# Segment maxima with part seams worked out once, and node blocks at every second group

**Profile.** One profiled execution on the slowest core, in us unless ns is written; L12 is line 12 of the kernel. 1 busy time (PEld: TensorE's weight loads), 2 busy tenths in 40 slices (PEclk: granted clock), 3 DMA queues, 4 the chain that ended last, 5 costly groups with the idle time before them and its releaser, 6 DMA issues. The chain is left out here.

```text
span 1577.2 us, 30720 instructions
## 1 busy us (share of the span) xinstructions
PE 1257.3 (80%) x8201; PEld 1039.5 (66%) x8202; DVE 1119.3 (71%) x3030; ACT 660.0 (42%) x1684; POOL 901.6 (57%) x883
## 2 busy tenths in 40 slices
PE   5688888888666660689898989898988997498998
PEld 4556656657666650578786877777777776276876
DVE  8645545546444442278888888888888988787994
ACT  0111111111111110677676767677767774143332
POOL 0277667677777775767676767777777762000000
PEclk9955555556566655899999999999999999699999
DMA  9100000010000001545454544545454544401002
GB/s 305 22 26 22 22 27 23 23 28 14 9 9 9 8 9 16 146 111 140 111 134 121 129 125 121 133 114 140 110 141 108 143 111 63 141 1 43 0 0 82
DMA packets 112385, 119.81 MB, mean 76 GB/s; under 512 B 68839, under 2 KB 89399, under 8 KB 112055
## 3 DMA queue, kind: packets, MB, share of 16 engines
q0 software_dynamic: 39168, 86.26, 21.1%
q1 hardware_dynamic: 69406, 28.71, 7.5%
q10 hardware_dynamic: 3736, 4.06, 0.8%
HBM read 101.68 MB, written 17.23 MB: 75 GB/s over the span
## 5 line engine op out<-in xcount | busy, mean ns | idle before, releaser
L759 POOL DMA_INDIRECT kv<-kv_rows,rec x416 | 456.2, 1097 | 125.4 <-issue 121.9
L394 POOL DMA_INDIRECT edge_records<-record,slot x392 | 399.9, 1020 | 157.6 <-issue 147.2
L1053 PE MATMUL ps_z<-weighted,onehot 128*128 128x272 f32 x832 | 223.1, 405 | 2.4 <-DVE acc L985 2.3
L985 DVE TENSOR_TENSOR acc<-acc,ps_z 128x272 f32 x416 | 179.8, 432 | 61.1 <-DVE acc L985 27.6
L544 PEld LDWEIGHTS ps_a<-running,low_rows 128*128 128x128 f32 x784 | 150.8, 290 | 105.9 <-issue 64.2
L544 PE MATMUL ps_a<-running,low_rows 128*128 128x25 f32 x784 | 147.8, 348 | 75.7 <-ACT low_rows L411 75.7
L1053 PEld LDWEIGHTS ps_z<-weighted,onehot 128*128 128x128 f32 x832 | 148.0, 194 | 35.5 <-DVE acc L985 11.2
L1094 PE MATMUL ps_k<-kv,ident 128*128 128x128 f32 x832 | 157.6, 311 | 0.0
L1133 PE MATMUL ps_q<-q_sb,node_rows 128*128 x832 | 153.7, 306 | 0.0
L1133 PEld LDWEIGHTS ps_q<-q_sb,node_rows 128*128 128x128 f32 x832 | 127.4, 193 | 13.3
L1094 PEld LDWEIGHTS ps_k<-kv,ident 128*128 128x128 f32 x832 | 132.6, 201 | 4.6
(11 more groups left out here) (207 smaller groups left out, 2582.2 us busy)
## 6 DMA issues: line engine op xcount, KB each, us to landing
kv<-kv_rows,rec POOLq DMA_INDIRECT x416, 3.3
edge_records<-record,slot POOLq DMA_INDIRECT x392, 2.1
kv_rows<-kv_out SPq DMA_DIRECT2D x25, 192.0 KB, 1.9
edge_records<-empty SPq DMA_DIRECT2D x16, 286.0 KB, 10.9
rec<-edge_records SPq DMA_DIRECT2D x26, 176.0 KB, 3.7
x_sb<-in_x_dram ACTq DMA_DIRECT2D x1, 3072.0 KB
attr_sb<-in_edge_attr_dram SPq DMA_DIRECT2D x1, 2646.0 KB
x_again<-in_x_dram SPq DMA_DIRECT2D x4, 640.0 KB, 4.5
```

The costliest lines, as they stand in the source:

```text
L394: nc.gpsimd.indirect_dma_start(out=records, out_offset=bass.IndirectOffsetOnAxis(ap=slot[:, u, k:k + 1], axis=0), in_=record[:, u, k, :], ...
L759: nc.gpsimd.indirect_dma_start(out=kv[:, u, t, :], out_offset=None, in_=kv_rows, in_offset=bass.IndirectOffsetOnAxis(ap=rec[:, u, t, DST:D ...
L985: nc.vector.tensor_tensor(a, a, P_z[k][0:BN, 0:ACCW], ALU.add).then_inc(added, 1)
L1053: nc.tensor.matmul(P_z[k][0:BN, 0:ACCW], onehot[:, pz, bz * BATCH + k], weighted[:, bz % 2, k].rearrange("p h d -> p (h d)"), start=True, ...
```

**Starting point.**

| | before |
|---|---|
| median of 3 runs | 1581.99 us (1581.25 to 1585.24) |
| profiled execution's own time | 1579.0 us |
| its span | 1577.2 us |
| busy over the span: PE, DVE, ACT, POOL | 1257.3, 1119.3, 660.0, 901.6 us |
| mean granted TensorE clock | 0.825 |

**Computes.**

```python
# 3125 nodes of 256 features; 50000 edges (src, dst), sorted by dst
edge_index = jnp.stack([src, dst]); s, t = edge_index
xn = layernorm(x)
q, k, v = split(xn @ Wqkv + bqkv)                 # 16 heads: 8, 8 and 16 wide
qe = q[s] * SCALE + (edge_attr @ Wq_rpe + bq_rpe)
ke = k[t] + (edge_attr @ Wk_rpe + bk_rpe)
compat = einsum('ehd,ehd->eh', qe, ke)
m = segment_max(compat, s)
ex = exp(compat - m[s]); attn = ex / (segment_sum(ex, s)[s] + EPS)
x = x + segment_sum(v[t] * attn, s)               # attention over edges
x = x + ffn(layernorm(x))                         # the top 1561 rows by a router get the feed-forward
```

**Patch.** Node blocks are done in groups 0, 2, 4, ... 48 instead of groups 0 to 24. In `attend` scores are negated (minima instead of maxima). Which sources stand at the two ends of each of the 208 parts is read from DRAM once, and the penalties of all seams are put in a table of 16 partitions. PE makes the differences of neighbouring sources by a matmul in place of a transpose, and ACT scales them on the copy out of PSUM. The chain from part to part runs as scans of 8 elements on 16 partitions (one for each head); a matmul brings the ends there and another the carries back. Sizes, tiles and the order of the other work stay.

```diff
-        PAIRS_N = (GROUPS - 1) // 2
-        WITH_NODES = NB - 1
 
         def steps(eng, step):
-            step(0, 0, node=True)
-            step(1, 1, node=True)
-            with eng.Fori(0, WITH_NODES // 2 - 1) as t:
-                for u in range(2):
-                    step(t * 2 + (u + 2), u, node=True)
-            step(WITH_NODES, 0, node=True)
-            with eng.Fori(0, (GROUPS - NB - 2) // 2) as t:
-                for u in range(2):
-                    step(t * 2 + (u + NB), (u + NB) % 2)
-            for n in range(GROUPS - 2, GROUPS):
-                step(n, n % 2)
+            step(0, 0, node=0)
+            step(1, 1)
+            with eng.Fori(0, NB - 2) as t:
+                step(t * 2 + 2, 0, node=t + 1)
+                step(t * 2 + 3, 1)
+            step(GROUPS - 1, 0, node=NB - 1)
...
-            def step(n, u, node=False):
+            def step(n, u, node=None):
                 sp.wait_ge(scattered[u], (n - u) * (8 * HALF) + 16 * HALF)
                 sp.sem_inc(records_free, 1)
-                if node:
-                    sp.wait_ge(kv_ready, n + 1)
-                    sp.dma_start(kv_rows[bass.ds(n * BN, BN), :], kv_out[:]).then_inc(kv_stored, 16)
-                    sp.wait_ge(kv_stored, n * 16 + 16)
+                if node is not None:
+                    sp.wait_ge(kv_ready, node + 1)
+                    sp.dma_start(kv_rows[bass.ds(node * BN, BN), :], kv_out[:]).then_inc(kv_stored, 16)
+                    sp.wait_ge(kv_stored, node * 16 + 16)
                     sp.sem_inc(kv_out_free, 1)
...
-            nc.vector.tensor_scalar(bq_scaled[:], bqkv_sb[:, 0:QK], SCALE, None, ALU.mult).then_inc(bias_ready, 1)
+            nc.vector.tensor_scalar(bq_scaled[:], bqkv_sb[:, 0:QK], -SCALE, None, ALU.mult).then_inc(bias_ready, 1)
...
+            part_v = records.rearrange("(a j s) w -> a j s w", a=1, s=W)
+            with nc.allow_non_contiguous_dma(reason="two words of each part, once"):
+                sp.dma_start(end_row[:], part_v[:, :, 0:W:W - 1, SRC]).then_inc(ends_in, 16)
...
-                    nc.scalar.activation(cs[:], P_max[:], ACT.Copy).then_inc(rows_ready, 1)
+                    nc.scalar.activation(scores[:], P_max[:, 0:W], ACT.Copy)
+                    nc.scalar.activation(changes[:, 1:W], P_max[:, W + 1:2 * W], ACT.Abs, scale=BIG).then_inc(rows_ready, 1)
+                    act.wait_ge(table_step, 9)
+                    if not isinstance(m, int) or m > 0:
+                        act.wait_ge(max_step, m * MAX_STEPS - 6)
+                    nc.scalar.activation(pen[:], table[:, bass.ds(m, 1)].rearrange("h a t k -> h (a t) k"), ACT.Copy).then_inc(pen_ready, 1)
...
-                if b == 0 and exists(m, NSC):
-                    r = P_max[0:1, :].rearrange("a (e j k h) -> a e j h k", e=2, j=2, h=HEADS)
-                    act.wait_ge(end_sources_transposed, m + 1)
-                    act.activation(edges[:, 0, 1, :, 0:PARTS], r[:, 0, 1], ACT.Copy)
-                    act.activation(edges[:, 1, 1, :, 1:PARTS + 1], r[:, 1, 1], ACT.Copy).then_inc(end_sources_ready, 1)
-                    act.wait_ge(ends_transposed, m + 1)
-                    act.activation(edges[:, 0, 0, :, 0:PARTS], r[:, 0, 0], ACT.Copy)
-                    act.activation(edges[:, 1, 0, :, 1:PARTS + 1], r[:, 1, 0], ACT.Copy).then_inc(ends_ready, 1)
...
+            nc.vector.tensor_reduce(head_of[:], ident[:].rearrange("p (k h) -> p h k", h=HEADS), AX.X, ALU.add).then_inc(selectors, 1)
+            nc.vector.tensor_reduce(part_of[:, 0], ident[:].rearrange("p (k h) -> p k h", h=HEADS), AX.X, ALU.add).then_inc(selectors, 1)
+            nc.vector.tensor_reduce(part_of[:, 1], ident[:].rearrange("p (k h) -> p k h", h=HEADS), AX.X, ALU.add).then_inc(selectors, 1)
+            nc.vector.tensor_copy(heads_wide[:], ident[0:HEADS, None, 0:HEADS].broadcast_to([HEADS, PARTS, HEADS])).then_inc(selectors, 1)
+            nc.vector.tensor_copy(steps_down[:, 0:1], ident[:, 0:1]).then_inc(selectors, 1)
+            nc.vector.tensor_tensor(steps_down[:, 1:128], ident[:, 1:128], ident[:, 0:127], ALU.subtract).then_inc(selectors, 1)
             dve.wait_ge(cleared, 6)
+            nc.vector.tensor_scalar(last_first[:, 0:1], ident[:, 127:128], -1.0, None, ALU.mult).then_inc(selectors, 1)
 
...
-            def mark_changes(m):
+            def chain_structure():
+                dve.wait_ge(ends_spread, 1)
+                first, last = ends[:, :, 0], ends[:, :, 1]
+                nc.vector.tensor_copy(ends[:], P_max[0:HEADS, 0:2 * NPART].rearrange("h (j e) -> h j e", e=2)).then_inc(table_step, 1)
+                dve.wait_ge(table_step, 1)
+                nc.vector.tensor_tensor(gaps[:, 1:NPART], first[:, 1:NPART], last[:, 0:NPART - 1], ALU.not_equal).then_inc(table_step, 1)
+                nc.vector.tensor_tensor(split[:], first, last, ALU.not_equal).then_inc(table_step, 1)
+                dve.wait_ge(table_step, 3)
+                nc.vector.tensor_scalar(gaps[:, 1:NPART], gaps[:, 1:NPART], BIG, None, ALU.mult).then_inc(table_step, 1)
+                nc.vector.tensor_scalar(split[:], split[:], BIG, None, ALU.mult).then_inc(table_step, 1)
+                dve.wait_ge(table_step, 5)
+                def by_chunk(row):
+                    return row.rearrange("h (n k) -> h n k", k=PARTS)
+                nc.vector.tensor_tensor(table[:, :, 0], by_chunk(split[:]), by_chunk(gaps[:, 0:NPART]), ALU.add).then_inc(table_step, 1)
+                nc.vector.tensor_tensor(table[:, :, 1], by_chunk(split[:]), by_chunk(gaps[:, 1:NPART + 1]), ALU.add).then_inc(table_step, 1)
+                nc.vector.tensor_copy(table[:, :, 2], by_chunk(gaps[:, 0:NPART])).then_inc(table_step, 2)
+            def scan_forward(m):
                 dve.wait_ge(rows_ready, m + 1)
-                counted(nc.vector.tensor_tensor(changes[:, 1:W], sources[:, 1:W], sources[:, 0:W - 1], ALU.not_equal))
-            def scale_changes(m):
+                counted(nc.vector.tensor_tensor_scan(run[:, 0], changes[:, 0:W], scores[:], BIG, ALU.add, ALU.min))
+            def scan_backward(m):
                 after(m, 1)
-                counted(nc.vector.tensor_scalar(changes[:, 1:W], changes[:, 1:W], -BIG, None, ALU.mult))
-            def scan_forward(m):
+                counted(nc.vector.tensor_tensor_scan(run[:, 1, ::-1], changes[:, W:0:-1], run[:, 0, ::-1], BIG, ALU.add, ALU.min))
+            def part_values(m):
                 after(m, 2)
-                counted(nc.vector.tensor_tensor_scan(run[:, 0], changes[:, 0:W], scores, -BIG, ALU.add, ALU.max))
-            def scan_backward(m):
+                counted(nc.vector.tensor_tensor(end_values[:], part_of[:], run[:, 1, 0:W:W - 1].unsqueeze(2).broadcast_to([128, 2, PARTS]), ALU.mult))
+            def carries(m):
+                dve.wait_ge(ends_gathered, m + 1)
+                dve.wait_ge(pen_ready, m + 1)
                 after(m, 3)
-                counted(nc.vector.tensor_tensor_scan(run[:, 1, ::-1], changes[:, W:0:-1], run[:, 0, ::-1], -BIG, ALU.add, ALU.max))
-            def flat(a):
-                return a.rearrange("a h k -> a (h k)")
-            def gaps(m):
-                dve.wait_ge(end_sources_ready, m + 1)
-                counted(nc.vector.tensor_tensor(gap[:, :, 0:PARTS], first_src, last_src[:, :, 0:PARTS], ALU.not_equal))
-                counted(nc.vector.tensor_tensor(split[:, :, 0:PARTS], first_src, last_src[:, :, 1:PARTS + 1], ALU.not_equal))
+                counted(nc.vector.tensor_tensor_scan(chain_f[:, 1:PARTS + 1], pen[:, 0], P_max[0:HEADS, PARTS:2 * PARTS], chain_f[:, 0:1], ALU.add, ALU.min))
+                counted(nc.vector.tensor_tensor_scan(chain_b[:, ::-1], pen[:, 1, ::-1], P_max[0:HEADS, 0:PARTS][:, ::-1], BIG, ALU.add, ALU.min))
                 after(m, 5)
-                counted(nc.vector.tensor_scalar(gap[:, :, 0:PARTS], gap[:, :, 0:PARTS], -BIG, None, ALU.mult))
-            def penalties(m):
-                after(m, 7)
-                counted(nc.vector.scalar_tensor_tensor(pen_f[:, :, 1:PARTS + 1], split[:, :, 0:PARTS], -BIG, gap[:, :, 0:PARTS], ALU.mult, ALU.min))
-                counted(nc.vector.scalar_tensor_tensor(pen_b[:, :, 0:PARTS], split[:, :, 0:PARTS], -BIG, gap[:, :, 1:PARTS + 1], ALU.mult, ALU.min))
-            def carries(m):
-                dve.wait_ge(ends_ready, m + 1)
+                counted(nc.vector.tensor_tensor(carry_heads[:, 0], chain_f[:, 0:PARTS], pen[:, 2], ALU.add))
+                counted(nc.vector.tensor_tensor(carry_heads[:, 1, 0:PARTS - 1], chain_b[:, 1:PARTS], pen[:, 2, 1:PARTS], ALU.add))
+                after(m, 6)
+                counted(nc.vector.tensor_copy(chain_f[:, 0:1], chain_f[:, PARTS:PARTS + 1]))
+            def full_maxima(m):
+                dve.wait_ge(carry_spread, m + 1)
+                counted(nc.vector.tensor_tensor(carry_parts[:], part_of[:], P_max[:, 2 * PARTS:4 * PARTS].rearrange("p (j k) -> p j k", k=PARTS), ALU.mult))
                 after(m, 9)
```

(141 more changed lines are left out.)

**Effect.** Run time went down by 4.3%.

The changed kernel takes 1515.0 us (median of four runs, 1514.29 to 1517.95) against 1583.08 us before on the same chip: the ratio is 0.9573, 95% interval 0.9554 to 0.9592. The profiled execution has a span of 1513.9 us, 63.3 us less than before.

A forecast was written before the change was run, and what follows sets the result against it. The prediction took PE, DVE and POOL as all close to full in the attention stage, with POOL's 23.8 us a chunk and PE's own work binding after the change. Sum: 1582 - 52 - 18 + 3, about 1515 us, range 1492 to 1548.

The forecast's parts named there:

- The attention stage, 52 us forecast: Attention stage: a chunk falls from 26.3 to 24.3 us, 2.0 us x 26 = 52 us saved.
- The sum took 2.0 us a chunk: Attention stage: saving a chunk, from 26.3 to 24.3 us, with DVE earlier.
- the first wait: Attention stage, step b = 1: PE's wait for the chain's end, 1.25 us a chunk, should go.
- most of the second: Attention stage, step b = 1: most of PE's wait for the exponentials, 1.28 us a chunk, should go.
- PE, DVE and POOL are all close to full: Attention stage: of 100 us PE is busy 90, DVE 86 and POOL 73, POOL with issue gaps besides.
- the 2.8 us that DVE was to lose a chunk: Attention stage, steps b = 0 and b = 1: 4.1 us of DVE instructions dropped, about 1.3 us added.
- not seven: Attention stage, DVE: the change adds seven small instructions a chunk, by the smallest rows about 1.3 us.
- PE's saving of 0.5 us a chunk: Attention stage: PE itself saves about 0.5 us of small matmuls.
- The placing stage, 18 us forecast: Placing stage: node blocks spread over every second group save 18 us, half of 25 x 1.5 = 37 us.
- I take half: Placing stage: only 18 of 37 us counted, as POOL's DMAs are also longer beside the node work.
- That PE's and DVE's work would fit under POOL's: Placing stage: with node blocks spread over every second group, PE's work fits under POOL's.
- The start of the attention stage, 3 us forecast: Attention stage's start: reading the ends and building the table costs about 3 us.

**Why the total was right and its parts were not.**

The change made the kernel 4.3% faster, 1583.1 to 1515.0 us, by two causes of about equal size. In the placing stage (49 groups) POOL, which writes the records with eight indirect DMAs a group, had to wait for DVE's slots (the places of the records) in 24 of the 25 groups that also had a node block: DVE and PE took 11.9 us for such a group, and POOL began about 0.8 us after the slots were written. With node blocks at every second group DVE writes the slots 6 us or more ahead, and POOL goes through the stage at 10.47 us a group, close to its own eight times 1.26 us. With that part alone the time fell by 38 us. In the attention stage (26 chunks, each in four steps b = 0 to 3) DVE reaches the end of the chain, the scans that carry the maxima from part to part, 2.3 us sooner after its first instruction of the maxima, so that PE's wait for it, 1.24 us a chunk, is gone; a chunk takes 1.30 us less. With that part alone the time fell by 33 us.

- **The total.** The forecast was 1515 us in a range of 1492 to 1548; the median is 1515.0 us. That they are equal is chance: two terms missed by about 16 and 21 us to opposite sides.
- **The attention stage, 52 us forecast, 31 us in the trace.** The sum took 2.0 us a chunk, from the end of the first wait, PE's for the chain, and of "most of the second", PE's for the exponentials. The step that failed is the second: that wait was to shrink with an earlier DVE, and it is 1.31 us a chunk as before (1.28). It does not hang on when DVE is free. Its way begins with the matmul by which PE itself brings the carries to DVE (the carry matmul): DVE's two last scans, then ACT's exponentials, take about 4.0 us from there, and PE has 2.7 us of work until it needs them. When PE comes 1.3 us sooner, the whole loop comes 1.3 us sooner. The timeline of one chunk after the change shows it (the exponentials are L854):

```profile
998.96 0.39 PE L1094 MATMUL ps_max<-carry_heads,heads_wide 16*128 16x16 f32 x2
...
999.80 1.35 DVE L960 TENSOR_TENSOR_SCAN run<-changes,carry,score_rows 128x256 f32<-128x256 f32 x1
...
1001.07 0.62 PE L1062 MATMUL ps_z<-weighted,onehot 128*128 128x272 f32 x2
1001.19 0.75 DVE L962 TENSOR_TENSOR_SCAN run<-changes,carry,run 128x256 f32<-128x256 f32 x1
...
1002.49 0.42 ACT L854 ACTIVATE weight_rows<-shifted 128x257 f32<-128x257 f32 x1
...
1002.96 0.44 PE L1119 MATMUL ps_max<-ident,weight_rows 128*128 128x128 f32 x2 [1.27 <-ACT weight_rows L854]
```

- **"PE, DVE and POOL are all close to full".** PE is; DVE is not what bounds. One more DVE multiplication of 0.65 us a chunk outside the way from the carry matmul to the exponentials cost nothing (1517.8 us), and the same one on this way, right behind the carry matmul, cost about 27 us (1547.0 us). So the 2.8 us that DVE was to lose a chunk were the wrong measure; what counts is the part of them that PE stood waiting for. They were also too many: DVE's busy time fell by 2.0 us a chunk. Eight small instructions came, not seven, and their means add up to 1.5 us, not 1.3. With 2.6 us of DVE work a chunk put back ahead of the chain's end, PE's wait there came back (2.6 us) and the kernel took 1629.5 us; that shows that PE waits for DVE at this place, and not how much the change gave.
- **PE's saving of 0.5 us a chunk** did not show: its busy time is 23.8 us a chunk against 23.6. Small transposes went, but a matmul for the differences of sources came.
- **The placing stage, 18 us forecast, 33.6 us in the trace.** The step that failed is "I take half": POOL's DMAs were taken to stay longer beside the node work. Their mean over the stage fell from 1020 to 986 ns; a long one (1.85 us) came once in nearly every group with a node block. It cost nothing by itself there, as POOL stood waiting for DVE's slots at the end of the same group. Once DVE is ahead, 10.47 us a group is what POOL's own DMAs take. That PE's and DVE's work would fit under POOL's was right, and almost all of the 25 x 1.5 = 37 us was given back.
- **The start of the attention stage, 3 us forecast:** from the last scatter to the first product 0.7 us more.
- **A term that was not in the sum** is TensorE's clock. Between 701 and 1289 us (22 chunks) it fell four times before, for 3.4 to 6.8 us each (17 us in all), and in the same 22 chunks after (668 to 1227 us) not once. Over the whole stage it stood at its lower level, half speed, for 38 us before and 19 us after. At half speed that is at most half of the difference, so of the 31 us at most 10 come this way. It was not measured by itself, and it is not steady: with the placing stage alone changed, the same attention code stood at the lower level for 51 us.

What the wait that is left is worth stays open. Letting PE do three of its four sums ahead of it made the kernel about 7 us slower (1524.5 us): the wait only moved, since the second sum needs a PSUM bank that DVE frees only behind the same scans. An order of DVE that frees the bank sooner was not tried.

**What to carry to other kernels.**

Price a saving on an engine by the wait that ends on it, not by its busy time, and ask of each wait where its clock starts: a wait for an answer to the waiting engine's own request comes along unshortened when that engine gets faster. Where side work is bunched in some steps of a loop whose pace is otherwise set by another engine, look at how far ahead the work for that engine is ready: here it was ready 0.80 us before its use in the steps with side work and some 9 us in most others. Spread over every second step the side work fitted under the pace of POOL, and 33.6 of 37 us came back.

**What the runs showed of the hardware.**

DVE's first scan with the carry (256 elements on 128 partitions, both inputs in SBUF) has two durations. In the 26 chunks of the changed kernel it took 1.28 to 1.35 us in all 15 in which POOL's subtraction of two SBUF tiles had begun less than 0.1 us before it, and 0.75 us in the 11 others. One pair of the first kind, and POOL in a chunk of the second (DVE's scan there is at 898.62 us):

```profile
999.78 0.81 POOL L756 TENSOR_TENSOR attr_rest<-rec,attr_parts 128x304 f32<-128x304 f32 x1
999.80 1.35 DVE L960 TENSOR_TENSOR_SCAN run<-changes,carry,score_rows 128x256 f32<-128x256 f32 x1
```

```profile
896.19 0.81 POOL L756 TENSOR_TENSOR attr_rest<-rec,attr_parts 128x304 f32<-128x304 f32 x1
```

The Trainium skill's page "SBUF — State Buffer", section "Who interferes with whom", says that a DVE instruction with two SBUF inputs contends with a GpSimd instruction that reads SBUF, and that the order of issue decides who blocks. On the first the trace agrees, with 0.6 us. On the second the order of starts alone does not tell: before the change there are six chunks in which the scan took 1.49 to 1.67 us although it had begun 0.13 to 0.31 us ahead of the subtraction, and two, 0.31 and 0.37 us ahead, in which it kept its 0.75 us and the subtraction took 1.03 and 0.97 us instead of 0.80. In this kernel the 0.6 us lie on the way that PE waits for.

The long indirect DMAs have one place too. All 34 of over 1.2 us in the placing stage before, and all 12 after, began while DVE compared two bf16 tiles for the one-hot rows (1024 elements on 128 partitions, 1.22 us). The earlier in the comparison such a DMA began, the longer it lasted: 1.85 us from 0.2 us behind the comparison's start, 1.39 us from 0.66 us, 0.96 us, as elsewhere, from 1.1 us. So the long ones all end about 2.05 us behind its start. One, after the change, began 0.01 us behind it and kept its 0.96 us. One such pair, in the kernel before:

```profile
273.88 1.23 DVE L452 TENSOR_TENSOR low_hot_b<-iota_b,low_b 128x1024 bf16<-128x1024 bf16 x1
...
274.08 1.85 POOL L394 DMA_INDIRECT edge_records<-record,slot  x1 [0.31 <-issue]
```

No run isolates this.

TensorE's granted clock from 700 to 1200 us differed with PE's waits in b = 1: 1.00 with about 1.4 us of waits a chunk (the changed kernel), 0.99 with 2.5 us (before), 0.97 with 2.1 us, nearly all in one piece, before the exponentials, and 0.87 with 2.6 us in one piece at the carry matmul and 0.8 us behind it. It was 0.96 with 2.3 us where only the placing stage was changed, in the same attention code that had 0.99 before, so the waits alone do not fix it. In the run at 0.87, 115 us were lost to extra DVE work of 26 x 2.6 = 68 us.
